# Wider one-hot rows, a deeper ring of input rows and staging copies on ScalarE in a two-layer graph network

### What is the reference?

```python
h = relu(layernorm(x))
deg = segment_sum(ones, src);  dis = where(deg > 0, deg ** -0.5, 0)
w = where(src == dst, 0, dis[src] * edge_weight * dis[dst])
x = x + segment_sum(w[:, None] * h[dst], src) + (dis * dis)[:, None] * h
h = relu(layernorm(x))
f = silu(edge_attr_50 @ We1 + be1) @ We2 + be2
agg = segment_sum(h[src] * f, dst)
x = x + h + silu(agg @ Wn1 + bn1) @ Wn2 + bn2
```

### Which lines change?

`hot_r`, `iota_r` and `squares` become 392 wide; TensorE still reads 391. ScalarE's loop over groups in stage A is written out, 39 groups long, in place of a loop of 13 turns of three. The ring of `x` rows holds 16 groups, so 16 loads are issued at the start; `gt`, `zt` and `s_now` stay rings of eight (`OUT_RING`). In stage B the copies of `d_all` and `s_all` go from VectorE to ScalarE, ahead of the normalisation.

```diff
+WIDE = T + 2
-RING = 8
+RING = 16
+OUT_RING = 8
...
-            hot_r = ph.enter_context(nc.sbuf_tensor("hot_r", [P, 3, K, T + 1], BF16))
+            hot_r = ph.enter_context(nc.sbuf_tensor("hot_r", [P, 3, K, WIDE], BF16))
...
-            iota_r = ph.enter_context(nc.sbuf_tensor("iota_r", [P, T + 1], F16))
+            iota_r = ph.enter_context(nc.sbuf_tensor("iota_r", [P, WIDE], F16))
...
-            squares = ph.enter_context(nc.sbuf_tensor("squares", [P, ACT_K, T + 1], BF16))
+            squares = ph.enter_context(nc.sbuf_tensor("squares", [P, ACT_K, WIDE], BF16))
...
-                        last = nc.tensor.matmul(deg[:, 0:T + 1], hot_q[0:n, b, :, j], hot_r[0:n, b, j, :],
+                        last = nc.tensor.matmul(deg[:, 0:T + 1], hot_q[0:n, b, :, j], hot_r[0:n, b, j, 0:T + 1],
...
-                with act.Fori(0, NG // 3) as i:
-                    for b in range(3):
-                        g = i * 3 + b
+                for g in range(NG):
+                    b = g % 3
...
                 def group(g, i, b, tiles, n):
                     if to := node_group_ahead(g, i, b, AHEAD[1]):
                         nodes_1.stats(dve, *to[:3], range(to[3]), to[4]).then_inc(nodes_1.stats_ready, 1)
-                    dve.wait_ge(stored[b], i * 32 + 16)
-                    nc.vector.tensor_copy(zt[0:n, b, 0:tiles, D], d_all[0:n, bass.ds(g * K, tiles)])
-                    steps.link(nc.vector.tensor_copy(s_now[0:n, b, 0:tiles], s_all[0:n, bass.ds(g * K, tiles)]))
+                    slot = b % OUT_RING
                     dve.wait_ge(g_ready, g + 1)
...
             def _(act):
                 def group(g, i, b, tiles, n):
+                    slot, cols = b % OUT_RING, bass.ds(g * K, tiles)
+                    act.wait_ge(stored[slot], uses(i, b) * 32 + 16)
+                    nc.scalar.activation(zt[0:n, slot, 0:tiles, D], d_all[0:n, cols], ACT.Copy)
+                    nc.scalar.activation(s_now[0:n, slot, 0:tiles], s_all[0:n, cols], ACT.Copy)
                     act.wait_ge(nodes_1.coef_ready, g + 1)
-                    act.wait_ge(stored[b], i * 32 + 16)
-                    nodes_1.norm(gt, b, range(tiles), n).then_inc(g_ready, 1)
+                    nodes_1.norm(gt, b, slot, range(tiles), n).then_inc(g_ready, 1)
```

More of the change, by code:

```diff
@@ L44 @@
 assert NG * K == T and NG % 3 == 0 and NG % 2 == 1 and PAIRS > 2
-assert RING % 2 == 0 and NG % 2 == 1 and 2 < NG % RING < RING
+assert RING % OUT_RING == 0 and OUT_RING % 2 == 0 and NG % 2 == 1 and 2 < NG % RING < RING
 assert max(AHEAD.values()) <= RING - 2 and DEEP % RING == 0 and DEEP < NG
@@ L199, in stats, with norm @@
                 return last
-            def norm(self, to, b, js, n):
+            def norm(self, to, b, slot, js, n):
                 for j in js:
                     at = b * K + j
-                    last = nc.scalar.activation(to[0:n, b, j, :], self.rows[0:n, b, j, 0:D], ACT.Relu,
+                    last = nc.scalar.activation(to[0:n, slot, j, :], self.rows[0:n, b, j, 0:D], ACT.Relu,
                                                 scale=self.coef[0:n, 0, at:at + 1], bias=self.coef[0:n, 1, at:at + 1])
@@ L260, in build, with uses @@
         nodes_1 = LayernormNodes(nodes_1_stack, "_n1", x, None, dis_all, AHEAD[1])
-        stored = [sem(f"stored{b}") for b in range(RING)]
+        stored = [sem(f"stored{b}") for b in range(OUT_RING)]
+        def uses(i, b):
+            return i * (RING // OUT_RING) + b // OUT_RING
         with ExitStack() as ph:
             hot_q = ph.enter_context(nc.sbuf_tensor("hot_q", [P, 3, P, K], BF16))
-            hot_r = ph.enter_context(nc.sbuf_tensor("hot_r", [P, 3, K, T + 1], BF16))
+            hot_r = ph.enter_context(nc.sbuf_tensor("hot_r", [P, 3, K, WIDE], BF16))
             iota_q = ph.enter_context(nc.sbuf_tensor("iota_q", [P, P, K], F16))
             q_short = ph.enter_context(nc.sbuf_tensor("q_short", [P, T + 1], F16))
-            iota_r = ph.enter_context(nc.sbuf_tensor("iota_r", [P, T + 1], F16))
+            iota_r = ph.enter_context(nc.sbuf_tensor("iota_r", [P, WIDE], F16))
             q = ph.enter_context(nc.sbuf_tensor("q", [P, T + 1], F32))
@@ L310, in _ @@
                     sp.dma_start(table[at:at + n, :], zeros[0:n, 0:table.shape[1]]).then_inc(stored[b], 16)
-                for b in range(4, RING):
+                for b in range(4, OUT_RING):
                     sp.dma_start(m_table[N + b:N + b + 1, :], zeros[0:1, 0:D]).then_inc(stored[b], 16)
@@ L320, in _ @@
                                allow_small_or_imprecise_dtypes=True).then_inc(consts_set, 1)
-                nc.gpsimd.iota(iota_r[:, :], [[1, T + 1]], base=0, channel_multiplier=0,
+                nc.gpsimd.iota(iota_r[:, :], [[1, WIDE]], base=0, channel_multiplier=0,
                                allow_small_or_imprecise_dtypes=True).then_inc(consts_set, 1)
@@ L442, in _ @@
                 act.wait_ge(consts_set, CONSTS)
-                with act.Fori(0, NG // 3) as i:
-                    for b in range(3):
-                        g = i * 3 + b
[L446 to L455, removed]
+                for g in range(NG):
+                    b = g % 3
+                    act.wait_ge(r_ready, g + 1)
+                    for m in range(ACT_K):
+                        at = K - ACT_K + m
+                        last = nc.scalar.activation(squares[:, m, :], iota_r[:, :], ACT.Square,
+                                                    scale=-1.0, bias=r_now[:, b, at:at + 1])
+                    last.then_inc(squares_ready, 1)
+                    act.wait_ge(squares_ready, g + 1)
+                    nc.scalar.activation(hot_r[:, b, K - ACT_K:K, :], squares[:, :, :], ACT.Relu,
+                                         scale=-1.0, bias=1.0).then_inc(act_hots_ready, 1)
+                    act.wait_ge(act_hots_ready, g + 1)
         with ExitStack() as ph:
@@ L464, in flag @@
                 return ph.enter_context(nc.semaphore(name))
-            gt, zt = buf("gt", [P, RING, K, D]), buf("zt", [P, RING, K, ZW])
-            s_now = buf("s_now", [P, RING, K])
+            gt, zt = buf("gt", [P, OUT_RING, K, D]), buf("zt", [P, OUT_RING, K, ZW])
+            s_now = buf("s_now", [P, OUT_RING, K])
             xt, g_ready = nodes_1.rows, flag("g_ready")
@@ L479, in group @@
                         nodes_1.load(sp, *to)
-                    sp.dma_start(node_rows(g_table, g, tiles), gt[0:n, b, 0:tiles, :]).then_inc(stored[b], 16)
-                    sp.dma_start(node_rows(z_table[0:N, :], g, tiles), zt[0:n, b, 0:tiles, :]).then_inc(stored[b], 16)
+                    sp.dma_start(node_rows(g_table, g, tiles), gt[0:n, b % OUT_RING, 0:tiles, :]
+                                 ).then_inc(stored[b % OUT_RING], 16)
+                    sp.dma_start(node_rows(z_table[0:N, :], g, tiles), zt[0:n, b % OUT_RING, 0:tiles, :]
+                                 ).then_inc(stored[b % OUT_RING], 16)
                 with sp.Fori(0, NG // RING - 1) as i:
@@ L487, in _ @@
                     group(g, g // RING, g % RING, *size(g))
-                for b in range(RING):
-                    sp.wait_ge(stored[b], 16 + 32 * len(range(b, NG + 1, RING)))
+                for b in range(OUT_RING):
+                    sp.wait_ge(stored[b], 16 + 32 * len(range(b, NG + 1, OUT_RING)))
             @block.vector
             def _(dve):
-                steps.eng = dve
-                for b in range(RING):
+                for b in range(OUT_RING):
                     nc.vector.memset(zt[:, b, :, D + 1:ZW], 0.0).then_inc(fill_set, 1)
@@ L505, in group @@
                         last = nc.vector.scalar_tensor_tensor(
-                            out=zt[0:n, b, j, 0:D], in0=xt[0:n, b, j, :], scalar=s_now[0:n, b, j:j + 1],
-                            in1=gt[0:n, b, j, :], op0=ALU.mult, op1=ALU.add)
+                            out=zt[0:n, slot, j, 0:D], in0=xt[0:n, b, j, :], scalar=s_now[0:n, slot, j:j + 1],
+                            in1=gt[0:n, slot, j, :], op0=ALU.mult, op1=ALU.add)
                     last.then_inc(z_ready, 1)
-                node_groups(dve, group, steps, 1)
+                node_groups(dve, group)
             @block.gpsimd
@@ L1006, in banks @@
                 return [ph.enter_context(nc.psum_tensor(f"{name}{b}", [P, 2 * P], F32)) for b in range(2)]
-            mn = buf("mn", [P, RING, K, D])
+            mn = buf("mn", [P, OUT_RING, K, D])
             hidden = buf("hidden5", [P, 2, 2 * P])
             mt_p, out_p = banks("mt_p"), banks("out_p")
-            sums_in = [flag(f"sums_in{b}") for b in range(RING)]
+            sums_in = [flag(f"sums_in{b}") for b in range(OUT_RING)]
             rows_out = [flag(f"rows_out{slot}") for slot in range(DEEP)]
@@ L1040, in load @@
                     tiles, n = size(c)
-                    sp.dma_start(mn[0:n, c % RING, 0:tiles, :], node_rows(m_table[0:N, :], turns[c], tiles)
-                                 ).then_inc(sums_in[c % RING], 16)
```

(12 more changed lines are left out.)

### Where does the old version spend its time?

The page is one execution under the profiler, slowest core; times in us unless marked ns, Lnnn a source line. Parts: engine busy times, 40 slices in busy tenths (PEclk is TensorE's granted clock), DMA queues, the critical chain, the costliest instruction groups (busy, mean ns, idle before and its releaser), DMA issues. The chain is left out here.

```text
span 3172.9 us, 34619 instructions
## 1 busy us (share of the span) xinstructions
PE 1374.4 (43%) x5671; PEld 1069.7 (34%) x5671; DVE 1421.6 (45%) x6343; ACT 940.9 (30%) x2286; POOL 2171.8 (68%) x2076
## 2 busy tenths in 40 slices
PE   5300122222222222222216656755766667666487
PEld 3200122222222222222214444544545445445376
DVE  9999412222121212121225545545545455554376
ACT  7677200000000000000014433434434434344244
POOL 1255688888888888888857777777777787776200
PEclk9855555555555555555557675566566665566799
DMA  2099644444444444444335455455445555554596
GB/s 79 27 396 394 185 82 82 83 78 84 81 84 81 81 83 81 81 83 82 59 70 122 94 104 114 101 101 116 101 100 118 104 113 104 101 118 81 181 413 254
DMA packets 279350, 388.42 MB, mean 122 GB/s; under 512 B 42348, under 2 KB 228872, under 8 KB 279304
## 3 DMA queue, kind: packets, MB, share of 16 engines
q1 hardware_dynamic: 141704, 283.79, 26.3%
q0 software_dynamic: 137600, 104.17, 25.5%
HBM read 206.85 MB, written 170.45 MB: 119 GB/s over the span
## 5 line engine op out<-in xcount | busy, mean ns | idle before, releaser
L712 POOL DMA_INDIRECT m_table<-sums,sums_at x391 | 627.4, 1605 | 199.8 <-issue 145.3
L712 POOL DMA_INDIRECT z_table<-sums,sums_at x391 | 630.1, 1612 | 139.7 <-issue 112.4
L977 PE MATMUL pair_sums<-got,same 128*128 128x128 f32 x392 | 154.1, 497 | 1146.1 <-DMA got<-g_table,gather_at 890.2
L977 PEld LDWEIGHTS pair_sums<-got,same 128*128 128x128 f32 x392 | 97.9, 310 | 1201.9 <-issue 1120.5
L686 POOL DMA_INDIRECT got<-z_table,gather_at x391 | 391.1, 1000 | 122.3 <-issue 118.7
L686 POOL DMA_INDIRECT got<-g_table,gather_at x391 | 388.0, 992 | 119.3 <-issue 119.3
L900 ACT ACTIVATE sums<-pair_sums 128x256 f32<-128x256 f32 x196 | 75.0, 383 | 1172.1 <-PE pair_sums L981 1168.6
L732 DVE COPY gather_at<-dst_i 128x10 int32 (+2 forms) x40 | 6.8, 173 | 897.5 <-DMA got<-g_table,gather_at 892.9
L959 PE MATMUL pair_sums<-same,message 128*128 128x256 f32 x390 | 208.5, 632 | 344.4 <-DVE message L806 344.4
L968 PE MATMUL weighed_p<-w1n,turned_sums 128*128 128x128 f32 (+1 forms) x782 | 201.1, 405 | 133.1 <-ACT turned_sums L894 133.1
L806 DVE TENSOR_TENSOR message<-normed,filter_p 128x256 f32<-128x256 f32 x196 | 82.3, 420 | 368.7 <-PE filter_p L942 259.4
(11 more groups left out here) (132 smaller groups left out, 3082.8 us busy)
## 6 DMA issues: line engine op xcount, KB each, us to landing
z_table<-zt SPq DMA_DIRECT2D x39, 660.0 KB, 8.4
zr<-z_table SPq DMA_DIRECT2D x39, 660.0 KB, 7.0
rows_n<-in_x SPq DMA_DIRECT2D x39, 640.0 KB, 6.6
g_table<-gt SPq DMA_DIRECT2D x39, 640.0 KB, 7.2
spread<-in_src_by_tile SPq DMA_DIRECT2D x195, 128.0 KB, 3.3
m_table<-zeros SPq DMA_DIRECT2D x195, 128.0 KB, 3.3
spread<-in_dst_by_tile SPq DMA_DIRECT2D x195, 128.0 KB, 3.0
mn<-m_table SPq DMA_DIRECT2D x39, 640.0 KB, 7.0
```

The costliest lines, as they stand in the source:

```text
L712: pool.indirect_dma_start(sums_table[:, :], bass.IndirectOffsetOnAxis(sums_at[0:n, b, j:j + 1], axis=0), sums[0:n, b, j, :], None, compute ...
L977: last = nc.tensor.matmul(bank_[0:n, 0:D], same_[:, 0:n], data[0], start=True, stop=(len(pair) == 1))
```

### What were the times without the change?

| what | value |
|---|---|
| median of three runs | 3184.35 us (3181.09 to 3185.41) |
| profiled execution: own time, span | 3174.65 us, 3172.9 us |
| stage A, by the timeline | one-hots from about 16 to 122 us, degrees and coefficients to 143 us |
| stage A, 40 to 80 us: VectorE, ScalarE, TensorE busy; DMA share | 40.00 us (152 instructions), 36.34 us, 28.47 us; 0.00 |
| stage B, by the timeline | about 143 to 337 us |
| stage B, 200 to 240 us: VectorE, ScalarE, GpSimd busy; DMA share | 39.01, 31.20, 22.78 us; 1.00 at 396 GB/s |
| granted TensorE clock, 40 to 80 us and 200 to 240 us | 1.00 and 0.50 of full speed |

### Faster or slower?

Run time stayed within half a per cent, down by 0.29%.

The changed kernel takes 3175.06 us (median of 14 runs, 3163.45 to 3188.44); the kernel before took 3182.11 us beside it (14 runs, 3174.86 to 3191.95). The two medians lie 7 us apart. The ratio, estimated over all these runs and not the quotient of the medians, is 0.9971, with a 95% interval of 0.9957 to 0.9985: faster by about 9 us, between 5 and 14. The profiled execution took 3169.93 us, with a span of 3168.1 us.

What follows compares the result with a forecast made beforehand. The prediction took VectorE, without idle time, to bound stage A and saw no real VectorE gap in stage B. Savings of 21 us in stage A and 10 us in stage B sum to 31 us: 3153 us, range 3140 to 3172.

Steps and rivals of the forecast that it cites:

- The failed step: Stage A, VectorE: even-width one-hot rows fall from 0.23 to near 0.13 us, taking 0.8 us from a 2.66 us group.
- ScalarE's written-out loop: Stage A: writing the loop out should leave one table load in place of 13, each 1.28 us.
- new pace of 2.13 us: Stage A: ScalarE becomes slower than VectorE and sets about 2.13 us a group; 39 groups save 39 x 0.53 = 21 us.
- The copies in stage B: Stage B: moving the copies to ScalarE, about 0.5 us a group there, saves 0.33 us in each of 36 groups.
- The 10 us forecast: Stage B: 0.33 us from 36 groups, less 1.5 us at both ends, saves 10 us.
- Both ends together: Stage B: 1.5 us taken off the saving at both ends, where ScalarE leads.
- Full DMA queues at 396 GB/s: Stage B: the DMA queues are full at 396 GB/s, so a faster VectorE alone would run into them.
- the deeper ring: Eight more loads, 5.2 MB or 13 us, fall into stage A's idle DMA; eight buffers hold the stores' remaining lag.

### Why was the prediction wrong?

**The measured outcome and its main cause.** The kernel became faster by 0.29% (0.15 to 0.43%), some 9 us of 3182, and not by the 31 us forecast. The gain is the two staging copies that left VectorE in stage B: moved alone, with everything else as before, they gave 3172.41 us, a ratio of 0.9973 (0.9955 to 0.9992), as much as the whole change. In the trace of one execution with the copies put back on VectorE and all else changed, the next stage began 3.7 us later than before, in place of 7.3 us earlier.

**The failed step: an odd width of 391 holds 16-bit one-hot rows at the 32-bit pace, and 392 columns make them 0.13 us.** It was worth 21 of the 31 us, and it gave nothing. No row of the kernel before gave the 0.13 us. A row takes 0.23 us from start to start at 391 and at 392 columns, in the two kernels and side by side in one execution of a kernel with rows of both widths. Rows of 196 columns took about 0.18 us there, so a column costs about 0.25 ns: the rows already ran at about twice the pace of the two-tensor comparison in the same loop. The remaining 0.13 us is not columns, and 0.06 us of it comes with the per-partition value, since against a constant a row took 0.17 us. The error in reading was to compare mean durations (361 ns against 386 ns for a 32-bit instruction of the same width). With the next row starting after 0.23 us, a duration of 361 ns overlaps it; and the mean duration fell to 341 and 312 ns in later kernels while the starts stayed 0.23 us apart. The starts give the pace, and a pace at one size can't be split into columns and fixed cost.

The Trainium skill, page "VectorE: DVE Perf Modes", section "What auto-detection actually checks", gives the fastest mode to an instruction with 16-bit data at unit steps and one source, if source and result lie in SBUF and their outermost counts are both even or equal. By that rule 391 to 391 is as good as 392 to 392, and the trace agrees, 0.23 us for both. The Trainium skill's "Vector Engine (DVE) Microarchitecture Reference", section "5.2 Measured stream behaviour on trn2", gives about 75 ns for each instruction beside its columns, measured on 32-bit data. The row against a constant agrees with 0.07 us, and the one with a per-partition value differs with 0.13 us.

**ScalarE's written-out loop.** That it takes 12 of 13 table loads away was right: ScalarE's busy time in 40 us of stage A fell from 36.34 to 29.91 us. It was to set the new pace of 2.13 us; as VectorE kept its 2.67 us, ScalarE only waits longer. Width and loop alone gave a ratio of 0.9994 (0.9973 to 1.0015), with stage B starting at 143.17 us, against 143.19 us.

**The copies in stage B.** Right in direction, and nearly in size: 0.40 us a group in place of the 0.33 us forecast (5.00 to 4.60 us), and ScalarE had room for them; they cost it 0.2 us a group, not 0.5 us. The 10 us forecast became 7.3 us by the start of the next stage. Of 14.0 us (35 groups at 0.40) the longer loop gave back 2.75 us where it turned over, and the last three groups 3.8 us, where VectorE waited for ScalarE: about 3.4 us in the first of them, because ScalarE's coefficients came late, and 0.2 us in each of the others for the copies that ScalarE now makes. Both ends together had been priced at 1.5 us, and the turn of the loop at nothing.

**Full DMA queues at 396 GB/s, and the deeper ring against them.** A DMA share of 1.00 was read as a limit that a faster VectorE would run into, unless eight more loads fell into stage A. 396 GB/s was only what VectorE asked for: 1.99 MB a group in 5.00 us. The limit exists, but lies higher. With the copies moved alone and a ring of eight, 4.60 us a group asks for 432 GB/s, and the queues held 418 to 421 GB/s for 130 us; what sets that rate was not tested. Eight buffers nearly bridged the difference: only four groups near the end were 4.86 us apart. So the deeper ring, which was to make the gain possible, was hardly needed, and its longer loop took back what it gave: without it the next stage began at 333.60 us, with it at 333.37 us. A ring of 16 without the longer loop was not run.

### What carries over to other kernels?

Before paying for a better mode of an instruction, measure how its pace changes with its size: two widths in one loop tell columns from fixed cost, where one duration can't. A DMA share of 1.00 beside a compute engine without gaps doesn't tell which of them is the limit: here it stood at 396 GB/s, and at 1.02 with 419. Work out what rate the compute engine asks for, and look at what the rate does when the engine is given less to do. Small instructions on the engine that sets the pace cost more than their bytes suggest (two copies of ten elements per partition, with their wait, cost 0.40 of 5.00 us), and go cheaply to an engine that waits (0.2 us a group on ScalarE).

### What did the runs show that was not expected?

With a loop of 16 groups VectorE stops once, where the loop turns over: for 2.75 us in the changed kernel, 3.28 us with the copies put back, and 2.85 us with one-hot rows of several kinds. Loops of eight groups, which turn over three times, show no such stop, and neither does ScalarE's loop of 16 groups, whose body holds 192 computing instructions against VectorE's 320. The profile names no wait. That the longer body's instructions come late is a guess that no run tested. It fits that a packet of the instruction queue moves inside the stop in all three executions (between 220.0 and 220.5 us in the changed kernel, whose stop ends at 222.16), and that the queue moved 43 packets in place of 35.

One GpSimd instruction on 20 columns took 2.71 us in place of 0.23 us. It lasts from 309.77 to 312.48 us in the changed kernel, and VectorE's ten additions of that moment run from 309.70 to 312.39 us, the first such block with next to no statistics ahead of it. With the copies moved alone the same moment held another GpSimd instruction for 2.59 us. The three versions with copies on VectorE between statistics and additions show no GpSimd computation over 0.45 us in stage B. Other GpSimd instructions overlap such additions without harm, so what holds this one is open. It delays ScalarE's coefficients by about 2.5 us at the end of stage B.
